# Node degrees from a column of ones in the layer-one table, and half of the fine counts as sums of signs on ScalarE

### Which function is being tuned?

```python
def _sage_conv(x, src, dst, W_l, b_l, W_r):
    gathered = jnp.take(x, src, axis=0)
    summed = jax.ops.segment_sum(gathered, dst, num_segments=N_NODES)
    deg = jax.ops.segment_sum(jnp.ones_like(dst, dtype=x.dtype), dst, num_segments=N_NODES)
    mean_nb = summed / jnp.maximum(deg, 1.0)[:, None]
    return mean_nb @ W_l + b_l + x @ W_r

h = jax.nn.relu(_sage_conv(layernorm(x), src, dst, W1_l, b1, W1_r))
x = x + _sage_conv(h, src, dst, W2_l, b2, W2_r)
x = x + experts(layernorm(x))        # 8 experts, top 2, gelu
```

### What was edited?

Three things change. The table of layer one gets rows of 520 instead of 512 fp16 values: 256 high, a column of ones, and the low half from 264 on. The product with the high half is 257 columns wide, so the degree of each destination stands in column 256 of the accumulator; VectorE takes its reciprocal per tile ahead of `mean`. The 56 counts of `degrees` and the round trip of the degrees through DRAM go. Of the four fine counts per batch VectorE makes two, directly on int32 (the cast to int16 goes), and ScalarE the other two as sums of signs; it does batches 0 and 1 between the square root and the scaling of the third part of x, and the others behind it.

```diff
+XW = 520
+ONE = D
+LO = (D + 8, D)
-        xs = part(arena, 0, NT * 512).rearrange("p (t c) -> p t c", c=512)
+        xs = part(arena, 0, NT * XW).rearrange("p (t c) -> p t c", c=XW)
 # SyncE
-            sp.wait_ge(s_deg, 1)
-            sp.dma_start(deg_d.rearrange("(q p d) -> p q d", p=GP, d=BATCH), deg8[:, :, :]).then_inc(s_deg_out, 16)
-            sp.wait_ge(s_deg_out, 16)
-                sp.dma_start(deg[:, :], deg_d.rearrange("(t p) -> p t", p=P)).then_inc(s_deg_in, 16)
 # GpSimd, low_x
+                pool.memset(xs[:, t, ONE:ONE + 1], 1.0)
-                pool.tensor_tensor(xs[:, t, D:2 * D], xraw[q % 2], xs[:, t, 0:D], ALU.subtract).then_inc(s_xs, 1)
+                pool.tensor_tensor(xs[:, t, LO[0]:LO[0] + D], xraw[q % 2], xs[:, t, 0:D], ALU.subtract).then_inc(s_xs, 1)
 # ScalarE
+            def fine(q):
+                act.wait_ge(s_fine[q], 16)
+                for g in range(2):
+                    last = act.activation(bank[7][0:GP, 0:FW], wfine[:, q, :, 0], ACT.Sign,
+                                          bias=half3[:, q, 2 + g:3 + g], accum_out=fsign[:, q, g:g + 1])
+                    ch.link(last)
+                act.nop().then_inc(s_fsign, 1)
+            def norm_x(q, between=()):
+                sd_x(q)
+                for f in between:
+                    fine(f)
                 act.wait_ge(s_norm, q + 1)
...
             for q in range(2, NX):
-                norm_x(q)
+                norm_x(q, FINE_AT if q == 2 else ())
+                if q == 2:
+                    for f in range(len(FINE_AT), NQ):
+                        fine(f)
 # TensorE, sums
-                    for h in range(2):
-                        last = pe.matmul(into[:, 0:D], adj[slot][:, a * P:(a + 1) * P],
-                                         table[:, a, h * D:(h + 1) * D],
-                                         start=(a == 0 and h == 0), stop=(a == NT - 1 and h == 1))
+                    block = adj[slot][:, a * P:(a + 1) * P]
+                    width = D if layer else ONE + 1
+                    pe.matmul(into[:, 0:width], block, table[:, a, 0:width], start=(a == 0), stop=False,
+                              skip_group_check=True)
+                    last = pe.matmul(into[:, 0:D], block, table[:, a, LO[layer]:LO[layer] + D],
+                                     start=False, stop=(a == NT - 1), skip_group_check=True)
 # VectorE
-                ch.link(dve.tensor_copy(fine16[q % 2], wfine[:, q, :, 0]))
-                for g in range(SUB):
-                    last = dve.tensor_scalar(junk[0:GP, g * FW:(g + 1) * FW], fine16[q % 2], bnd[:, q, g:g + 1], 0.0,
+                for g in range(2):
+                    last = dve.tensor_scalar(junk[0:GP, g * FW:(g + 1) * FW], wfine[:, q, :, 0], bnd[:, q, g:g + 1], 0.0,
                                              ALU.is_lt, ALU.add, accum_out=cnt[:, q, g:g + 1])
-                dve.tensor_scalar(lo_i[:, q, :], cnt[:, q, :], rowf_[:, 2, q:q + 1], 2.0, ALU.add, ALU.mult
+                dve.tensor_scalar(lo_i[:, q, 0:2], cnt[:, q, 0:2], rowf_[:, 2, q:q + 1], 2.0, ALU.add, ALU.mult)
+                dve.wait_ge(s_fsign, q + 1)
+                dve.tensor_scalar(lo_i[:, q, 2:4], fsign[:, q, :], -1.0, row2[:, q:q + 1], ALU.mult, ALU.add
                                   ).then_inc(s_lo, 1)
-            def degrees(q):
-                for i in range(BATCH):
-                    last = dve.tensor_scalar(junk[0:GP, i * WIN:(i + 1) * WIN], dl[:, q, i // GRP, 0:WIN],
-                                             float(i % GRP), 0.0, ALU.is_equal, ALU.add, accum_out=deg8[:, q, i:i + 1])
-                ch.link(last)
-                if q > 0:
-                    degrees(q - 1)
-            degrees(NQ - 1)
+            def degree(t, count, sums_done=None):
+                if sums_done is not None:
+                    dve.wait_ge(s_acc[0], sums_done)
+                ch.link(dve.tensor_scalar(deg[:, :], count, 1.0, None, ALU.max))
+                ch.link(dve.reciprocal(rdeg[:, bass.ds(t, 1)], deg[:, :]))
...
                     if post and j == M_AT - M_AT % WIDE:
+                        degree(t - 1, acc[1 - slot][:, ONE:ONE + 1], t)
                         mean(t - 1, 1 - slot, 0)
```

More of the change, by code:

```diff
@@ L74 @@
 LAG = 3
+FINE_AT = (0, 1)
+XW = 520
+ONE = D
+LO = (D + 8, D)
 Q_DVE = 4
@@ L105, in build @@
     coarse_d = dram("coarse_d", (COARSE,), I32)
-    deg_d = dram("deg_d", (NPAD,), F32)
     split_d = dram("split_d", (NE, P, WE), F16)
@@ L131, in part @@
             return v if dt == F16 else v.bitcast(dt)
-        xs = part(arena, 0, NT * 512).rearrange("p (t c) -> p t c", c=512)
[L135 to L138, removed]
+        xs = part(arena, 0, NT * XW).rearrange("p (t c) -> p t c", c=XW)
+        wfine = part(arena, NT * XW - 4 * NQ * FW, NQ * FW * 2, I32, GP).rearrange("p (q w e) -> p q w e", q=NQ, e=2)
+        assert NT * XW - 4 * NQ * FW >= 3 * QT * XW
+        hs = part(arena, NT * XW, NT * 512).rearrange("p (t c) -> p t c", c=512)
+        A0 = NT * XW + NT * 512
         adj = [part(arena, A0 + i * NT * P, NT * P) for i in range(2)]
         wts = arena[:, :].rearrange("p (e w) -> p e w", w=WE)
-        o = NT * 512
+        o = NT * XW
         wd = part(arena, o, NQ * SUB * WINX * 2, I32, GP).rearrange("p (q s w e) -> p q s w e", q=NQ, s=SUB, e=2)
@@ L151, in build @@
         erow = part(arena, o, 2 * (E_ROWS + 1), I32).rearrange("p (n e) -> p n e", e=2)
-        assert o + 4 * (E_ROWS + 1) <= NE * WE and EARLY * WE <= NT * 512
+        assert o + 4 * (E_ROWS + 1) <= NE * WE and EARLY * WE <= NT * XW
         work = sb("work", [P, 2 * 6656], F16)
@@ L169, in build @@
         crow16 = part(work, 2 * COARSE, COARSE, I16, GP)
-        fine16 = [part(work, (3 + i) * COARSE, FW, I16, GP) for i in range(2)]
         sblk = part(work, 0, NQ * SUB * WIN, I32, GP).rearrange("p (q s w) -> p q s w", q=NQ, s=SUB)
@@ L176, in build @@
         assert NQ * SUB * (2 * WIN + WINX) + SUB * FW <= 2 * 6656 and E_ROWS <= SUB * FW
-        assert 5 * COARSE <= NQ * SUB * (2 * WIN + WINX) and FW <= COARSE
+        assert 3 * COARSE <= NQ * SUB * (2 * WIN + WINX)
         onehots = sb("onehots", [P, RING * SUB * (P + KW)], F16)
@@ L202, in build @@
         bnd = sb("bnd", [GP, NQ, SUB], F32)
-        half = sb("half", [GP, NQ], F32)
         signs = sb("signs", [GP, NQ], F32)
@@ L209, in build @@
         vj = sb("vj", [GP, NQ, SUB], F32)
-        deg8 = sb("deg8", [GP, NQ, BATCH], F32)
-        deg = sb("deg", [P, NT], F32)
+        deg = sb("deg", [P, 1], F32)
+        half3 = sb("half3", [GP, NQ, SUB], F32)
+        fsign = sb("fsign", [GP, NQ, 2], F32)
+        row2 = sb("row2", [GP, NQ], F32)
         rdeg = sb("rdeg", [P, NT], F32)
@@ L328, in build @@
         s_flag = sem("s_flag")
-        s_deg = sem("s_deg")
-        s_deg_out = sem("s_deg_out")
-        s_deg_in = sem("s_deg_in")
+        s_fsign = sem("s_fsign")
         s_oh = sem("s_oh")
@@ L453, in _ @@
             load_pair(0, 0)
-            sp.wait_ge(s_deg, 1)
-            sp.dma_start(deg_d.rearrange("(q p d) -> p q d", p=GP, d=BATCH), deg8[:, :, :]).then_inc(s_deg_out, 16)
-            sp.wait_ge(s_deg_out, 16)
-            with nc.allow_non_contiguous_dma(reason="nodes onto partitions"):
-                sp.dma_start(deg[:, :], deg_d.rearrange("(t p) -> p t", p=P)).then_inc(s_deg_in, 16)
             def general(layer):
@@ L463, in general @@
                 with sp.Fori(0, NT) as t:
-                    sp.dma_start(table_d[bass.ds(t * P, P), :], tables[layer][:, bass.ds(t, 1), :].rearrange(
-                        "p a c -> p (a c)")).then_inc(s_table, 16)
-                sp.wait_ge(s_table, 16 * NT * (layer + 1))
+                    for h in range(2):
+                        sp.dma_start(table_d[bass.ds(t * P, P), h * D:(h + 1) * D],
+                                     tables[layer][:, bass.ds(t, 1), h * LO[layer]:h * LO[layer] + D].rearrange(
+                                         "p a c -> p (a c)")).then_inc(s_table, 16)
+                sp.wait_ge(s_table, 32 * NT * (layer + 1))
                 def tile(t, slot, first=False):
@@ L717, in _ @@
                     pool.wait_ge(s_whl_out[i], 16 * NW // 2)
-                pool.wait_ge(s_table, 16 * NT)
+                pool.wait_ge(s_table, 32 * NT)
                 with pool.Fori(0, NT) as t:
                     gathers(t, 0)
-                pool.wait_ge(s_table, 32 * NT)
+                pool.wait_ge(s_table, 64 * NT)
                 with pool.Fori(0, NT // 2) as i:
@@ L776, in _, with sd_x @@
             act.activation(ftab[:, 0, :], fi_i[:, :], ACT.Copy).then_inc(s_iota, 1)
-            def norm_x(q):
+            def sd_x(q):
                 t = slice(q * QT, (q + 1) * QT)
@@ L783, in norm_x @@
                                ).then_inc(s_sd, 1)
+            def fine(q):
[6 more added lines that the diff above has]
+            def norm_x(q, between=()):
+                t = slice(q * QT, (q + 1) * QT)
```

(28 more changed lines are left out.)

### What does the profiler show before the change?

The page is one execution under the profiler, slowest core; times in us unless marked ns, Lnnn a source line. Parts: engine busy times, 40 slices in busy tenths (PEclk is TensorE's granted clock), DMA queues, the critical chain, the costliest instruction groups (busy, mean ns, idle before and its releaser), DMA issues.

```text
span 2299.8 us, 64140 instructions
## 1 busy us (share of the span) xinstructions
PE 2056.9 (89%) x21169; PEld 1806.2 (79%) x21170; DVE 1484.1 (65%) x4237; ACT 1110.3 (48%) x2012; POOL 583.3 (25%) x473
## 2 busy tenths in 40 slices
PE   0069999989898999999999999999299999999996
PEld 0058888777777888888888888888189999999996
DVE  5977676676777677344444444444377787778775
ACT  5456666567777555333333333333144444444443
POOL 4600000025555100022232223222123222222322
PEclk9999999999999999999999999999699999999998
DMA  8324444345656222264544455444653332333332
GB/s 186 115 58 171 154 175 148 129 164 205 211 201 221 114 112 113 78 227 148 162 165 154 150 168 159 154 151 147 120 184 48 48 48 48 49 47 50 46 50 33
DMA packets 135981, 293.86 MB, mean 128 GB/s; under 512 B 48272, under 2 KB 107792, under 8 KB 122624
## 3 DMA queue, kind: packets, MB, share of 16 engines
q1 hardware_dynamic: 90896, 209.13, 28.1%
q0 software_dynamic: 35808, 77.74, 14.1%
q10 hardware_dynamic: 9232, 6.44, 0.9%
HBM read 164.31 MB, written 128.96 MB: 128 GB/s over the span
## 4 chain that ended last, share of the span: by engine, by line
PE 75%; DVE 13%; issue 5%; DMA 3%; ACT 2%; SPq 1%; DVEq 0%; POOL 0%; ACTq 0%; POOLq 0%
PE bank L1008 36%; PE bank L1219 12%; PE bank L1235 12%; PE bank L1035 6%; DVE onehots L1430 5%; PE bank L999 5%; PE bank L1021 1%; PE bank L1018 1%; DMA arena<-split_d 1%; PE bank L1206 1%; DVE work L1317 1%; DVE sel L1592 1%; DMA xs_d<-work 1%; DMA arena<-in_x 1%; DVE i L1588 1%
## 5 line engine op out<-in xcount | busy, mean ns | idle before, releaser
L1008 PE MATMUL bank<-arena 128*128 128x256 f16 x9604 | 1214.7, 273 | 0.0
L1008 PEld LDWEIGHTS bank<-arena 128*128 128x128 f16 x9604 | 886.6, 98 | 90.0
L858 ACT ACTIVATE arena<-bank 128x392 f16<-128x392 f32 x784 | 378.2, 497 | 271.2 <-PE bank L999 258.5
L967 ACT ACTIVATE work<-bank,eb1T,cc 128x256 f32<-128x256 f32 x448 | 252.8, 564 | 330.3 <-PE bank L1219 329.4
L1219 PE MATMUL bank<-work,arena 128*128 128x256 f16 x2688 | 367.9, 274 | 1.1 <-DVE work L1695 1.1
L1235 PE MATMUL bank<-arena,work 128*128 x2688 | 366.2, 273 | 0.0
L999 PE MATMUL bank<-onehots 128*128 128x98 f16 x3136 | 272.4, 209 | 57.9 <-DVE onehots L1430 24.1
L999 PEld LDWEIGHTS bank<-onehots 128*128 128x128 f16 x3136 | 213.6, 99 | 107.9 <-DVE onehots L1430 48.7
L1235 PEld LDWEIGHTS bank<-arena,work 128*128 128x128 f16 x2688 | 262.9, 98 | 30.6 <-issue 0.2
L1219 PEld LDWEIGHTS bank<-work,arena 128*128 x2688 | 261.5, 98 | 31.4 <-issue 1.3
L757 POOL DMA_INDIRECT out_nodes<-work,ml x112 | 174.2, 1555 | 432.4 <-DVE work L1713 381.9
(11 more groups left out here) (197 smaller groups left out, 1896.6 us busy)
## 6 DMA issues: line engine op xcount, KB each, us to landing
adj_d<-arena SPq DMA_DIRECT2D x47, 1568.0 KB, 5.4
arena<-adj_d SPq DMA_DIRECT2D x47, 1568.0 KB, 6.5
arena<-in_L_ffn_W SPq DMA_DIRECT2D x32, 512.0 KB, 6.1
work<-in_L_ffn_W POOLq DMA_DIRECT2D x32, 512.0 KB, 5.8
split_d<-work POOLq DMA_DIRECT2D x32, 512.0 KB, 4.9
work<-xs_d SPq DMA_DIRECT2D x56, 256.0 KB, 2.7
arena<-split_d POOLq DMA_DIRECT2D x5, 2048.0 KB, 10.6
arena<-in_x SPq DMA_DIRECT2D x7, 896.0 KB, 5.5
```

The costliest lines, as they stand in the source:

```text
L858: act.activation(view.rearrange("p a (s n) -> p a s n", n=GRP), cps[j % 2][:, 0:SUB * KW].rearrange("p (s a n) -> p a s n", s=SUB, n=GRP), ...
L967: act.activation(gel[c % 2], hps[c % 4][:, 0:FT], ACT.Gelu, bias=eb1T[:, bass.ds(e, 1), c], scale=cc[:, 3:4]).then_inc(s_gel, 1)
L1008: last = pe.matmul(into[:, 0:D], adj[slot][:, a * P:(a + 1) * P], table[:, a, h * D:(h + 1) * D], start=(a == 0 and h == 0), stop=(a == NT ...
```

### What were the times without the change?

| | before |
|---|---|
| median of 3 runs | 2302.79 us (2298.64 to 2304.11) |
| profiled execution | 2301.7 us, span 2299.8 us |
| TensorE matmul busy | 2056.9 us, 89% |
| VectorE busy | 1484.1 us, 65% |
| ScalarE busy | 1110.3 us, 48% |
| GpSimd busy | 583.3 us, 25% |
| L1008, `sums` of both layers, 128x256 | 9604 matmuls |
| L1349, `degrees` | 56 operations |
| L1317, fine counts | 28 operations |

### What did the forecast say?

TensorE was taken to bound the kernel from about 135 us on, behind a preamble of VectorE, ScalarE and GpSimd. 12.5 us gained, about 3 paid: 9 to 10 us off 2302.8, so 2293 us, range 2284 to 2304.

### What happened to the run time?

The kernel now needs 0.63% less time.

The median fell from 2301.94 to 2287.19 us, by 14.75 us; the ratio is 0.9937 with a 95% interval of 0.9924 to 0.995. The profiled execution has a span of 2285.4 us (2299.8 before), at a granted clock of 0.986.

A forecast was written before the change was run, and what follows sets the result against it.

The forecast's parts named there:

- 12.5 us gained: Preamble: last table split on GpSimd starts near 117 instead of 129.5 us, 12 to 13 us gained.
- 3 paid: About 1 us for the 257th column in 2401 products, plus 2 us allowed for VectorE's operations per tile.
- the gathers would not be faster: Preamble: finer counts do not speed GpSimd directly, as its gathers already run back to back.
- GpSimd's wait for normalization would close: Preamble: a table split's 6.88 us wait for ScalarE, late because VectorE reaches the statistics after the counts, should close.
- the last split was put near 117 us: Preamble: GpSimd's last table split, which releases TensorE, starts near 117 instead of 129.5 us.
- two later waits of GpSimd: Preamble: waits of 5.15 and 5.70 us shrink, since VectorE no longer carries the degrees.
- what cannot shrink: End of preamble: two reductions with 5.70 us before one and 7.46 behind the other, then the 4.01 us last split.
- half of each batch's counting: Preamble: two of four counts and the cast leave VectorE, about 1.5 us of each batch's 3.08.
- ScalarE's fourteen signs: Preamble: about 0.6 us each, fitting ahead of the last split.
- 3 us for layer one: Wider products about 1 us; two VectorE operations per tile, about 0.65 us, mostly hidden, 2 us allowed.
- TensorE's 0.86 us wait that bore VectorE's name: Layer one tile: wait ends behind ScalarE's eviction; VectorE was about 0.4 us ahead, so most of 0.65 us hides.
- The feared way to the other side: Layer one: 0.65 us falls on TensorE in most of 48 tiles, about 30 us, near 2320 us; slower 0.12.

The follow-up runs named there:

- the shared counts alone: Kernel before with only the fine counts split between VectorE and ScalarE, degrees still on VectorE, table rows of 512; 2290.5 us against 2298.29, ratio 0.9966.
- the column of ones alone: Kernel after with the cast and all four fine counts back on VectorE, no signs; 2288.08 us against 2298.29, ratio 0.9955.

### Why was the prediction right, and which of its steps were off?

**The main cause.** The kernel became 14.75 us faster (2301.94 to 2287.19) because VectorE, freed of half the fine counts and of the degrees, reaches the statistics of x and the last keys earlier in the preamble, and with them GpSimd's last table split, which releases TensorE, starts at 115.35 instead of 129.46 us. TensorE's first count, 1.14 us behind the end of that split before and after, comes 14.4 us earlier, and everything behind it takes as long as before. With the shared counts alone the first count came 6.2 us earlier, with the degrees from the column of ones alone 9.1 us; both causes are shown, and neither is the whole.

**Forecast: faster, 2293 us, in a range of 2284 to 2304. Measured: 2287.2.** The direction and the place held, and the mechanism in the main. The forecast sum was 12.5 us gained and 3 paid; measured are 14.4 us gained and nothing that stands out paid. Both terms of the sum were mis-sized on the cautious side. That the 12.5 us came within 2 us of the 14.4 is in part luck: one step behind it gave about 5 us less than was said, and a wait that was not on the list gave 3.7 more.

**Right: the gathers would not be faster, but GpSimd's wait for normalization would close.** The gathers on GpSimd were back to back before and after; its split of the fourth part of the table (the fourth of seven, not the third, as the prediction counts) waited 6.88 us for ScalarE before and 0.66 us after. With the degrees taken from the column of ones and the counts left as they were, the wait stayed at 6.85 us: it hangs on the counts.

**Mis-sized: the last split was put near 117 us and started at 115.35.** The prediction counted two later waits of GpSimd as shrinking, 5.15 and 5.70 us, and named the same 5.70 us among what cannot shrink. The wait of 5.15 us, for ScalarE's normalization, did shrink, to 0.68. The second statement was right: the idle stretch ahead of the first reduction is 5.85 us after the change, and no engine is named for it. What it did not count was another wait in the same view, 3.92 us of the second reduction for VectorE's violation count, which fell to 0.18 us. With the shared counts alone that wait was still 4.08 us, with the column of ones alone 0.18: it was the degrees.

**Off: half of each batch's counting, about 1.5 of 3.08 us, would be saved, with ScalarE's fourteen signs fitting in.** Over seven batches that is about 10 us. From the first operation to the last address the counts took 24.2 us before (45.91 to 70.11) and 19.1 after (45.60 to 64.72), so 5.1 us. The size for a batch held: where VectorE did not wait, one batch followed the other by 1.59 us (58.30 to 59.89). What failed is that the signs fit: in the third batch VectorE waited 5.54 us for them, because they stood in ScalarE's queue behind its scaling of the third part of x. A sign with its sum took 0.66 us and 0.19 for reading the sum, 0.82 from one to the next, where 0.6 was forecast. The last split came earlier than forecast all the same, because the violation count gave back the 3.74 us that the sum had not counted.

**Mis-sized on the safe side: 3 us for layer one.** Six products took 0.65 us to the next count in both (618.76 to 619.41 us before, 604.02 to 604.67 after, where three of the six have 257 columns). The pair of operations for the degree took 0.48 to 0.50 us ahead of the mean, against 0.65 forecast. Layer one from first to last count took 0.4 us more than before (811.1 and 810.7); the mean of two kernels with the column against two without gives 2.2 us, with a scatter of nearly 2, so what it costs is not resolved beyond that.

**Right: TensorE's 0.86 us wait that bore VectorE's name was ScalarE's.** TensorE waited from 622.08 to 622.94 us; counted in VectorE's order, the one-hots that it needed had ended at 621.72, and the eviction, which had stood behind a weight conversion, ended at 622.8. A wait of the same 0.86 us at 614.86 in the same trace bears the eviction's name, and so does the wait of after (0.74 us). When 0.58 us more of VectorE was put ahead of the mean in every tile, TensorE waited, in a tile with a weight conversion, 0.52 us for VectorE and only 0.16 us for ScalarE; 28 us of added work cost layer one 1.1 us. The feared way to the other side, 0.65 us on TensorE in most of 48 tiles, is refuted by that.

**Left open.** Whether the two parts overlap cannot be told. By the first count they would by 0.9 us (6.2 and 9.1 against 14.4), with a preamble that moved by 1.4 us between two kernels alike in it; by the measured times by 3 us (7.8 and 10.2 against 14.75), with an interval of 5 us or more on each. By the times alone the degrees from the column of ones (10.2 us) could not be told from both parts together either; that the shared counts add to them rests on the first count, 125.5 us without and 120.2 with them, and on the wait of 6.85 us that closes only with them.

### What carries over to other kernels?

A stage in which three engines hand work to each other is priced along the waits of the engine that finishes it: list every idle stretch of that engine with its releaser, and ask for each whether the change touches the releaser; the 3.92 us left off the list here are more than what the sum missed ahead of the first tile (1.9 us). Work moved to another engine saves nothing for as long as that engine is busy with something that stands ahead of it in its queue (here 5.1 us were saved of about 10). A wait named after one engine is checked against the times at which that engine and its rivals had finished, before a cost is put on it.

### What did the runs show of the hardware that was not expected?

Some VectorE operations of a few tenths of a microsecond took several while a table split ran on GpSimd. This is VectorE's timeline of after, the same operation in the third and in the fourth key step; GpSimd's split ran from 83.16 to 86.95 us.

```profile
80.94 0.43 DVE L1372 TENSOR_SCALAR work<-arena 112x512 int32<-112x512 int32 x1
...
83.54 3.70 DVE L1372 TENSOR_SCALAR work<-arena 112x512 int32<-112x512 int32 x1
```

The same operation took 0.43 and 3.70 us, and the long one ended 0.29 us behind the split; the 2.15 us of the address operation at 56.24 us also ended with a split (at 58.37). The kernel before has such stretches too. Not every operation is held: a reciprocal at 74.61 us took 0.20 us within the split from 74.11 to 77.68. The Trainium skill, "SBUF — State Buffer", section "SBUF: two separate sides", says that GpSimd shares a pair of ports with those VectorE operations that run in a two-port mode or, against a GpSimd operation that reads SBUF, have two inputs there, and that whichever starts first has the pair for its whole instruction; the trace agrees, 3.70 us beside a split that started first against 0.43 us without one.

The two reductions over partitions show 0.45 and 0.41 us of work in the trace of after, but GpSimd stood 5.85 us ahead of the first and 6.93 us behind the second, with no releaser, and much the same in every trace (5.55 to 5.85 and 6.92 to 7.46 us). What fills these stretches no view shows. They are 12.8 of the last 17.6 us between the end of the last split but one (101.47) and the end of the last (119.07).
